# Upper bound and rounding constant of the down layer's quantisation on GpSimd instead of VectorE

## What was changed

The last of VectorE's large operations on a tile, `min(h, 127) + MAGIC`, is done by GpSimd in the same step "Q" of the list. A new semaphore tells ScalarE that it is done, and VectorE's own count has six steps in a tile where it had seven. All other work is as it was.

```diff
+        q_clipped = sem("q_clipped")
@@ gpsimd, take(st)
                     elif kind == "X2" and c < NCH - 1:
                         pool.wait_ge(o4_hi_done, o4_n["X1", c] + 1)
                         nc.gpsimd.tensor_tensor(o4_lo[:], xc, o4_hi[:].bitcast(F32),
                                                 ALU.subtract).then_inc(o4_lo_done, 1)
+                    elif kind == "Q":
+                        n = tile_no(c, st[2])
+                        h = ht[:, st[2] % 2, :]
+                        pool.wait_ge(q_step, 6 * n + 6)
+                        nc.gpsimd.tensor_scalar(h, h, 127.0, MAGIC, ALU.min,
+                                                ALU.add).then_inc(q_clipped, 1)
@@ scalar, take(st)
                     elif kind == "Q1":
-                        act.wait_ge(q_step, 7 * n + 7)
+                        act.wait_ge(q_clipped, n + 1)
@@ vector, take(st), kind == "Q"
-                        dve.wait_ge(q_step, 7 * n + 5)
+                        dve.wait_ge(q_step, 6 * n + 5)
                         nc.vector.tensor_scalar(h, h, a[:, 0:1], -128.0, ALU.mult,
                                                 ALU.max).then_inc(q_step, 1)
-                        dve.wait_ge(q_step, 7 * n + 6)
-                        nc.vector.tensor_scalar(h, h, 127.0, MAGIC, ALU.min,
-                                                ALU.add).then_inc(q_step, 1)
```

More of the change, by code:

```diff
@@ L1435, in take @@
                                                 apply_absolute_value=True).then_inc(q_step, 1)
-                        dve.wait_ge(q_step, 7 * n + 1)
+                        dve.wait_ge(q_step, 6 * n + 1)
                         nc.vector.tensor_scalar(a[:, 1:2], a[:, 0:1], 1e-5, None,
                                                 ALU.max).then_inc(q_step, 1)
-                        dve.wait_ge(q_step, 7 * n + 2)
+                        dve.wait_ge(q_step, 6 * n + 2)
                         nc.vector.reciprocal(a[:, 2:3], a[:, 1:2]).then_inc(q_step, 1)
@@ L1443, in take @@
                                                 ALU.mult, ALU.mult).then_inc(q_step, 1)
-                        dve.wait_ge(q_step, 7 * n + 3)
+                        dve.wait_ge(q_step, 6 * n + 3)
                         nc.vector.tensor_scalar(a[:, 0:1], a[:, 2:3], 127.0, None,
                                                 ALU.mult).then_inc(q_step, 1)
-                        dve.wait_ge(q_step, 7 * n + 5)
+                        dve.wait_ge(q_step, 6 * n + 5)
                         nc.vector.tensor_scalar(h, h, a[:, 0:1], -128.0, ALU.mult,
                                                 ALU.max).then_inc(q_step, 1)
-                        dve.wait_ge(q_step, 7 * n + 6)
-                        nc.vector.tensor_scalar(h, h, 127.0, MAGIC, ALU.min,
-                                                ALU.add).then_inc(q_step, 1)
                     elif kind == "Z":
```

## The computation

```python
def act_quant(x):
    scale = 127.0 / jnp.clip(jnp.max(jnp.abs(x), axis=-1, keepdims=True), 1e-05, None)
    return jnp.clip(jnp.round(x * scale), -128.0, 127.0) / scale
...
val, gate = jnp.split(h @ up_w.T, 2, axis=-1)
h = val * jax.nn.gelu(gate, approximate=False)
y = act_quant(h) @ weight_quant(down_w).T + x
...
down = jax.nn.relu(jnp.einsum('bld,bnd->bln', x, Wd_b) + bd)
up = jnp.einsum('bln,bdn->bld', down, Wu_b) + bu
return x + up
```

## The kernel as it stood

| | |
|---|---|
| median of 3 runs | 819.87 us (819.6 to 820.38) |
| profiled execution, its own time | 821.95 us |
| its span in the profile | 820.1 us |
| TensorE busy | 734.3 us, 90% |
| VectorE busy | 564.8 us, 69% |
| ScalarE busy | 502.4 us, 61% |
| GpSimd busy | 144.5 us, 18% |
| mean granted TensorE clock | 0.954 |

### One profiled run, no edit

One profiled execution on the slowest core, in us unless ns is written; L12 is line 12 of the kernel. 1 busy time (PEld: TensorE's weight loads), 2 busy tenths in 40 slices (PEclk: granted clock), 3 DMA queues, 4 the chain that ended last, 5 costly groups with the idle time before them and its releaser, 6 DMA issues.

```text
span 820.1 us, 11150 instructions
## 1 busy us (share of the span) xinstructions
PE 734.3 (90%) x3942; PEld 423.9 (52%) x3942; DVE 564.8 (69%) x654; ACT 502.4 (61%) x848; POOL 144.5 (18%) x124
## 2 busy tenths in 40 slices
PE   7888949998999999999999889899998799888984
PEld 5746413333333333333343348677776576666763
DVE  4367537887888788788996416555858657879673
ACT  4444637776777777777878754346446654566551
POOL 4157210111020110000005825420220011001010
PEclk9879969999999999999999979999999999999998
DMA  6526873282563737342022212210000000000001
GB/s 184 178 90 169 212 168 112 81 157 76 125 143 84 185 92 138 125 72 40 7 60 71 72 34 66 76 52 0 1 1 0 1 1 0 26 1 0 26 1 51
DMA packets 41958, 61.09 MB, mean 74 GB/s; under 512 B 23344, under 2 KB 25520, under 8 KB 38384
## 3 DMA queue, kind: packets, MB, share of 16 engines
q1 hardware_dynamic: 41904, 60.39, 28.9%
HBM read 43.20 MB, written 15.34 MB: 71 GB/s over the span
## 4 chain that ended last, share of the span: by engine, by line
PE 69%; DVE 11%; ACT 8%; issue 5%; DMA 3%; SPq 2%; POOL 1%; ACTq 0%; DVEq 0%; POOLq 0%
PE ps L1660 15%; PE ps L1676 14%; PE ps L343 9%; PE ps L345 8%; PE ps L344 8%; PE ps L1615 7%; DVE neg_max L1287 2%; ACT probs L1028 2%; PE ps L1638 2%; DVE std L1364 2%; SPq L597 2%; DMA q_st<-max_parts 1%; PE ps L1756 1%; ACT hyp_sb L1042 1%; PE ps L1815 1%
## 5 line engine op out<-in xcount | busy, mean ns | idle before, releaser
L1287 DVE TENSOR_REDUCE neg_max<-ps 128x1 f32<-128x1024 f32 x256 | 302.6, 1219 | 87.8 <-PE ps L1615 87.5
L1028 ACT ACTIVATE probs<-ps 128x512 f32<-128x512 f32 x512 | 267.2, 604 | 98.6 <-PE ps L1660 98.5
L1660 PE MATMUL ps<-q_st,k_st 50*128 50x512 f32 x384 | 147.0, 457 | 17.5 <-DMA q_st<-max_parts 10.9
L1676 PE MATMUL ps<-probs,v_aug 128*17 128x512 f32 x1024 | 138.6, 614 | 0.7 <-ACT probs L1028 0.7
L1660 PEld LDWEIGHTS ps<-q_st,k_st 50*128 50x128 f32 x384 | 65.6, 187 | 127.9 <-ACT probs L1028 104.6
L1615 PE MATMUL ps<-k_st,q_st 48*128 48x512 f32 x384 | 119.1, 450 | 11.9 <-ACT hyp_sb L1042 7.5
L1615 PEld LDWEIGHTS ps<-k_st,q_st 48*128 48x128 f32 x384 | 54.6, 191 | 27.7 <-ACT hyp_sb L1042 11.9
L343 PE MATMUL ps<-up_hi,n_hi 128*128 128x512 f32 x128 | 56.5, 441 | 4.1 <-DVE ht L1424 4.0
L343 PE MATMUL ps<-n_hi,ffn_hi 128*128 128x512 f32 x128 | 55.8, 436 | 0.8 <-issue 0.8
L1402 DVE TENSOR_TENSOR gf<-act_sb,ps 128x512 f32<-128x512 f32 x32 | 21.9, 684 | 46.0 <-ACT act_sb L1115 45.7
L345 PE MATMUL ps<-up_lo,n_hi 128*128 128x512 f32 x128 | 51.9, 406 | 0.0
(11 more groups left out here) (191 smaller groups left out, 1176.5 us busy)
## 6 DMA issues: line engine op xcount, KB each, us to landing
hyp_w<-in_hyp SPq DMA_DIRECT2D x16, 1024.0 KB, 5.9
d_qk<-qk_sb SPq DMA_DIRECT2D x24, 256.0 KB, 3.7
q_st<-d_qk SPq DMA_DIRECT2D x30, 128.0 KB, 4.4
k_st<-d_qk SPq DMA_DIRECT2D x30, 128.0 KB, 7.4
unit_raw<-in_ffn SPq DMA_DIRECT2D x8, 384.0 KB, 6.0
x_t<-in_x SPq DMA_DIRECT2D x4, 512.0 KB, 5.9
d_qk<-qk_more SPq DMA_DIRECT2D x8, 256.0 KB, 2.6
d_o<-av_sb SPq DMA_DIRECT2D x64, 32.0 KB
```

The source lines that it names most:

```text
L1028: nc.scalar.activation(probs[:, score_slot(m)], ps[:, ST_BANK + m % 3, :], ACT.Exp, scale=SCALE).then_inc(exp_done, 1)
L1287: nc.vector.tensor_reduce(neg_max[:, u % 2, col:col + 1], ps[:, bank:bank + 2, :].rearrange("p h x -> p (h x)"), axis=AX.X, op=ALU.max, ne ...
L1660: nc.tensor.matmul(ps[:, ST_BANK + m % 3, :], k_st[slot][to, key:key + P], q_st[slot][to, at:at + CH], start=True, stop=True).then_inc(st_ ...
L1676: last = nc.tensor.matmul(ps[32 * j:32 * j + HD + 1, AV_BANK, :], v_aug[:, quad // NQ * KT + kt, quad % NQ * JH + j, :], probs[:, score_sl ...
```

## Timing with the edit

Slower: a run takes 2.1% more time than it did.

The kernel got slower: 837.29 us median (834.17 to 844.91, 4 runs) against 820.12 us (819.6 to 823.87, 4 runs), a ratio of 1.0213 with a 95% interval of 1.0132 to 1.0294. The profiled execution took 844.91 us and its span is 843.1 us.

The account below looks back on a forecast made before the run. TensorE was taken as nearly always busy in the up and down products, with a serial chain at the end. From 820: +9.5 late adapter product, -0.7 VectorE, +1 clock, -2 relief = 828 us; range 823.5 to 832.0.

Parts of the forecast that it names:

- the right stall: At the end, the low part for the adapter's chunk 2 product queues behind the last tile's moved operation: 9.5 us late.
- a longer operation that hides in chunks 0 to 2: In chunks 0 to 2 the conversion comes two slots later, so GpSimd's extra 2.9 us hide there.
- the conversion of one tile 1.1 us late: In chunk 3, tile (3,2)'s conversion comes 1.1 us later; tile (3,3)'s scaling then ends at 799.2, not 798.1.
- GpSimd's operation at 3.55 us: Moved add-and-min on 1024 columns takes 3.55 us on GpSimd, half of the 7.12 us on 2048 columns.
- The 0.7 us: At the end, VectorE no longer has the moved operation ahead of the adapter's operations: about 0.7 us comes back.
- The clock, mis-sized: After TensorE's idle stretch at the end, a lower granted clock loses about 1 us, an estimate.
- The relief of VectorE: Before the last two tiles, about five of 16 removed 0.695 us VectorE operations lie on the chain: 2 us gained.

## Review

### Why the prediction was wrong: the right stall, but found only once, and a ring not seen

The forecast was 828 us, with 832 as the upper bound; 837.3 was measured. Slower was right, and so was the kind of reason; two of its steps missed.

**The main cause.** GpSimd works through its queue in order, and the moved operation of a tile (the clip, 3.63 us) now stands ahead of the adapter's low part o_lo, for which TensorE waits: the input of one o_lo was ready at 756.1 us, but it started at 758.7, behind a clip. In the profile TensorE waited 18.1 us for o_lo in two places where it had not waited before. From the first row maximum of the layer to the end the profile after is 18.6 us longer; with o_lo put ahead of the clips in GpSimd's queue alone, 14.4 of them went away in the two stretches concerned, and the kernel took 828.2 us. It stayed above the kernel before, as the delay in chunk 3, told below, was still there. With the conversion of chunk 3 set one slot later as well, and all 16 clips still on GpSimd, the kernel took 819.5 us, a ratio of 0.9977 to before (0.9946 to 1.0007): the order of work in the queues of GpSimd and ScalarE accounts for the whole loss, and GpSimd's for the larger part.

**Step that failed: a longer operation that hides in chunks 0 to 2.** The conversion comes two slots later there, and the prediction let GpSimd's extra 2.9 us vanish in that. For the conversion on ScalarE that nearly held: of its 12.3 us of waits for GpSimd one of 1.9 us lies in chunk 0 and three, 10.4 us in all, in chunk 3. But GpSimd itself has other work in chunk 2. There o_lo of chunk 1 stands behind the clip of tile (2,2), just as that of chunk 2 stands behind the clip of the last tile. The prediction looked for the conflict only at the end. It cost 6.1 us at the adapter's first product of chunk 1, of which nothing was in the sum. About 1 us of it may be contention, as o_lo took 3.42 us there, with a VectorE product of 1.23 us started beside it, and 2.34 us at the end; no run separates it.

**Step that failed: the conversion of one tile 1.1 us late.** The prediction delayed one tile of chunk 3 once, by the longer operation. In fact the delay closes a ring: the GELU of a tile's second half is queued on ScalarE behind the conversion of the tile before, and the next scaling needs that GELU. Each tile of chunk 3 then takes 8.92 us, against 7.15 to 7.65 us before, and the stretch up to the last row maximum grew by 4.4 us. With the conversion one slot later in ScalarE's order the stretch fell by 4.8 us, and the kernel took 835.3 us, 2.0 us less.

**What held.** The prediction put GpSimd's operation at 3.55 us, half of an add-and-min on twice the columns, and it took 3.63 us. At L(2), the adapter's product of chunk 2, the last row maximum and the product now lie 8.8 us apart where they lay 0.1 us apart; the 9.5 us predicted for L(2) included 1.1 us of the ring. The 0.7 us that the missing clip was to give back at the adapter's first operation on VectorE came too: it started 0.67 us after its input was ready before, and 0.03 us after it now.

**The clock, mis-sized.** TensorE's granted clock was 0.58 over the 13.1 us in which it idled ahead of L(2), and 0.50 from L(2) to the adapter's second product, which is the lower of its two levels (1.2 of 2.4 GHz); before it was 1.00 there. That stretch took 6.51 us against 5.02 us, 1.5 of the 2.2 us lost after L(2); the prediction had 1 us. The windows of before, and the two of after:

```profile
795.65:800.67 5.02, 3.28 (x24) 2.47 (x25) 4.71 (x10) 2.64 (x3) 0.00 (x0) 1.00 0.00 0
```

```profile
803.36:816.46 13.10, 0.01 (x2) 0.04 (x1) 3.41 (x8) 2.00 (x3) 7.58 (x3) 0.58 0.00 0
...
816.46:822.97 6.51, 5.82 (x25) 4.03 (x25) 1.87 (x3) 2.75 (x3) 0.00 (x0) 0.50 0.00 0
```

(The columns are the stretch and its length, busy time and operations of TensorE, its weight loads, VectorE, ScalarE and GpSimd, then the granted clock and DMA.)

**The relief of VectorE.** 16 clips of 0.695 us leave it, 11.1 us, and its busy time fell by 8.7 us. The prediction counted 2 us of gain from them; in the profile the layer up to tile (2,2) is 2.7 us shorter. With both orders changed the ratio of 0.9977 has 1 inside its interval. How much of the 2.7 us is the relief itself isn't settled: the kernel before has one profile, and two kernels whose work is the same up to that tile (o_lo put ahead, with and without the later conversion in chunk 3) took 139.4 and 141.9 us for it.

**Cost of the operation or its place?** Both are needed. With a multiply-and-add of 1.05 us in the same place, the upper bound left out, the kernel took 820.8 us, a ratio of 1.0003: the stall at chunk 1's product and the ring vanish, and TensorE waits 6.7 us at L(2) alone, which a shorter stretch up to tile (2,2) offsets (138.4 us against 143.8). So the place by itself costs one wait; the 3.63 us make the other two.

### What to carry to other kernels

Before an operation goes to an idle engine, list what stands behind it in that engine's queue in every chunk, not only at the end, and ask who waits for that. Price it by the same arithmetic on that engine, and follow its consumer round: if the next input of the chain is queued behind the consumer, the added latency counts once a tile. A low busy share says nothing about either.

### What was not expected of the hardware

On GpSimd the time of a one-input operation depends on its arithmetic: on 128x1024 float32, minimum and add took 3.63 us and multiply and add 1.05 us, on the same tile in the same place, while VectorE took 0.69 us for the minimum and add. The Trainium skill, "GPSIMD Engine Reference", section "Engine selection", has GpSimd at roughly line rate with one input. The multiply-and-add comes near that here, with one column in about 1 ns (VectorE's scaling of such a tile takes 0.75 us); the minimum-and-add, at 3.5 ns a column, does not, and the measurement decides.

VectorE's scaling of a tile took 2.42 us in the kernel before, when it started at 789.72 beside a GpSimd subtraction that ran from 789.20 to 791.59; it ended 0.55 us after that one and takes 0.75 us alone. The Trainium skill, "SBUF — State Buffer", section "SBUF: two separate sides", says that the two engines share a pair of ports by an exclusive lock, for a VectorE operation in a two-port mode or with two inputs in SBUF, so that the later one waits for the whole instruction of the other. The trace agrees with that here, but not beside the clip. With both orders changed, a VectorE product of two SBUF tiles started at 753.52, 0.01 us after a clip on GpSimd. It took 2.10 us in place of 1.23 and ended at 755.62, 1.5 us before the clip did. There the product was slowed but did not wait for the whole clip, and the measurement decides.
